# First expert mixture: slot placement cut into sixteen pieces beside the second shared expert, and the first two experts' rows gathered there

## The chip, the cores and the metric

The kernel runs on one core of one Trainium2 chip. The metric is the device time of one launch in microseconds (us). In the profile PE is TensorE (matmuls), PEld its weight loads, DVE is VectorE, ACT is ScalarE, POOL is GpSimd and SP is SyncE. SP and POOL also issue DMA transfers; the indirect ones (a scatter or a gather by a list of row numbers) are all issued by POOL.

## The reference, cut to what matters

Two layers are computed on x of 4 x 1024 tokens by 256 features. Each layer is a cross attention followed by a mixture of experts; the change touches only the first layer's mixture:

```python
logits = flat @ gate_w                                   # 4096 tokens x 16 experts
scores = softmax(logits) + gate_b
_, topi = top_k(scores, 2)                               # first and second pick of a token
capacity = ceil(4096 * 2 / 16 * 1.25)                    # 640 slots per expert
def per_expert(gid, w1, w3, w2):
    match = topi == gid
    w_tok = sum(where(match, weights, 0.0), -1)
    vals, idx = top_k(where(match.any(-1), w_tok, -inf), capacity)
    return idx, swiglu(flat[idx], w1, w3, w2) * where(valid, vals, 0)[:, None]
out = zeros.at[idxs].add(ys) + mean over 2 shared experts of swiglu(flat, sw1, sw3, sw2)
```

An expert takes at most 640 of the tokens that picked it, those of the highest logits. Which tokens those are does not depend on the shared experts, and the shared experts need no routing.

## The kernel before

Tokens lie as 32 tiles of 128. The program is a row of blocks; at the end of each block all five engines meet at a barrier. The blocks around the change are, in order:

1. `normalise` writes the normalised rows to `xn_rows` in DRAM and makes the logits; `route0` makes both picks and a sort key per token and expert.
2. `shared_expert` with e = 0. A *unit* is one of the 4 chunks of hidden features for one block of 512 tokens; there are 8 blocks q of 4 chunks m, so 32 units u. For each unit PE runs 24 matmuls: 12 make the two hidden halves (`hidden`, lines 1170 to 1172), 12 multiply back to 256 outputs (`back`, lines 1340 to 1342). ACT takes the SiLU (line 1271) and the high half of the product (line 1263); DVE multiplies (`sh_gated`, line 1299), forms the low half (`sh_g_lo`, line 1284) and at the third unit of each block adds the previous block's result to `x_sb` (`add`, line 1290). PE's order is hidden of unit u+1, then back of unit u-1. Back of a block's first unit waits for `y_added`, since the four result banks `yb` are used again. In this block DVE also runs one step of a 32-step bit search per unit for each expert's threshold (lines 859 to 873).
3. `take`: DVE marks the chosen tokens and ranks them. Two prefix sums over tokens go over PE (lines 1030 to 1035) and a scan on DVE (line 1016).
4. `slots0`: DVE turns ranks into a slot number for each pick (lines 1150 to 1164): `r["slot"]`, `r["scatter"]` and `r["weight"]`.
5. `shared_expert` with e = 1: no search. POOL meanwhile clears the table `slot_token` in DRAM, scatters the token numbers to their slots with 64 indirect DMAs (32 tiles x 2 picks, line 1252), and reads the finished table back as `slot_ids` (line 1256).
6. `routed_experts`: SP loads expert weights into `ex_stage`, ACT and DVE split them (`ex_w_hi` line 1461, `ex_w_lo` line 1515). POOL gathers an expert's 640 rows into `ex_rows` with 5 indirect DMAs (line 1429); `ex_rows` has two halves, for experts of even and odd number. PE turns the rows (`ex_tb`, line 1564, in three groups), ACT and DVE split them (`ex_x_hi` line 1465, `ex_x_lo` line 1519), and then PE starts the first hidden layer `ex_h`. ACT and DVE do the three weight pieces ahead of the three row groups.

`Steps.then` issues an instruction and makes DVE wait for its end, so DVE's chains in `take` and `slots0` run one at a time.

Of the kernel before, what the change touches and what calls it, by code (L numbers as in the profile page):

```python
# [17 lines left out]
P = 128  # L18
# [1114 lines left out]

def slots0(nc, logits, first, second, chosen, rank, r):

    with ExitStack() as c2:
        sb2 = lambda n, s, d=F32: c2.enter_context(nc.sbuf_tensor(n, s, d))
        t1 = sb2("pick_chosen", [P, TT, E0])
        t2 = sb2("pick_value", [P, TT, E0])
        kept = sb2("kept", [P, 2, TT])  # L1140
        slot = sb2("slot_f32", [P, 2, TT])
        step_s = c2.enter_context(nc.semaphore("slots_step"))
        te = lambda t: t[:, :, :].rearrange("p e t -> p t e")
        with nc.Block() as block:
            @block.vector
            def _(dve):
                step = Steps(dve, step_s)

                for e in range(E0):
                    ins = dve.tensor_scalar(rank[:, e, :], rank[:, e, :], float(e * CAP0), None, ALU.add)  # L1150
                    step.done(ins)
                step.wait()
                for j, pick in enumerate((first, second)):
                    step.then(dve.tensor_tensor(t1[:, :, :], pick[:, :, :], te(chosen), ALU.mult))
                    step.then(dve.tensor_reduce(kept[:, j, :], t1[:, :, :], AX.X, ALU.add))
                    step.then(dve.tensor_tensor(t2[:, :, :], t1[:, :, :], logits[:, :, :], ALU.mult))
                    step.then(dve.tensor_reduce(r["weight"][:, j, :], t2[:, :, :], AX.X, ALU.add))
                    step.then(dve.tensor_tensor(t2[:, :, :], t1[:, :, :], te(rank), ALU.mult))
                    step.then(dve.tensor_reduce(slot[:, j, :], t2[:, :, :], AX.X, ALU.add))
                step.then(dve.tensor_copy(r["slot"][:, :, :], slot[:, :, :]))  # L1160

                step.then(dve.tensor_scalar(kept[:, :, :], kept[:, :, :], -1.0, -2.0 * SLOTS0, ALU.add, ALU.mult))
                step.then(dve.tensor_tensor(kept[:, :, :], kept[:, :, :], slot[:, :, :], ALU.add))
                step.then(dve.tensor_copy(r["scatter"][:, :, :], kept[:, :, :]))

# [15 lines left out]
class SharedWeights:  # L1181

    def __init__(self, nc, ctx, io):
# [5 lines left out]
        self.stage = sb("sh_stage", [P, 2, 1024])  # L1191
        self.loaded = [sem(f"sh_loaded{i}") for i in range(2)]
        self.hi_done, self.lo_done = sem("sh_w_hi_done"), sem("sh_w_lo_done")
# [19 lines left out]

def shared_expert(nc, io, cst, x_sb, xh, xl, ws, e, th, table, ids, scatter, sw):

# [7 lines left out]
    with ExitStack() as ctx:  # L1223
# [5 lines left out]
        hb = [ctx.enter_context(nc.psum_tensor(f"sh{e}_h{i}", [P, 2, 512], F32)) for i in range(2)]  # L1229
        yb = [ctx.enter_context(nc.psum_tensor(f"sh{e}_y{i}", [P, 512], F32)) for i in range(4)]  # L1230
        h_made = sem("h_made")
# [12 lines left out]
        with nc.Block() as block:  # L1244
            if e == 1:
                @block.gpsimd
                def _(pool):
                    pool.dma_start(table.rearrange("(p c) o -> p (c o)", p=P), cst["zero"][:, 0:SLOTS0 // P]).then_inc(zeroed, 16)
                    pool.wait_ge(zeroed, 16)
                    for t in range(TT):  # L1250
                        for j in range(2):
                            pool.indirect_dma_start(out=table, out_offset=bass.IndirectOffsetOnAxis(ap=scatter[:, j, t:t + 1].bitcast(U32), axis=0),
                                                    in_=cst["token"][:, t:t + 1], in_offset=None, bounds_check=SLOTS0 - 1,
                                                    oob_is_err=False).then_inc(scattered, 16)
                    pool.wait_ge(scattered, 16 * 2 * TT)
                    pool.dma_start(ids[:, :, :], table.rearrange("(e p j) o -> p e (j o)", p=P, j=NT0)).then_inc(read, 16)
                    pool.wait_ge(read, 16)

            @block.scalar
            def _(act):  # L1260
# [13 lines left out]

                block_(0)
                with act.Fori(1, NB) as q:
                    block_(q)
# [3 lines left out]
            def _(dve):  # L1281
# [4 lines left out]
                def add(q):  # L1286
                    dve.wait_ge(y_made, q + 1)
                    for j in range(4):
                        dst = x_sb[:, bass.ds(q * 4 + j, 1), :].rearrange("p a d -> p (a d)")
                        ins = dve.scalar_tensor_tensor(out=dst, in0=yb[j][:, 0:D], scalar=1.0 / NE, in1=dst, op0=ALU.mult, op1=ALU.add)  # L1290
# [19 lines left out]
                block_(0)  # L1310
                with dve.Fori(1, NB - 1) as q:
                    block_(q)
# [5 lines left out]
            def _(pe):  # L1318
# [13 lines left out]
                def back(u, q, m):  # L1332
# [5 lines left out]
                    for j in range(4):  # L1338
                        c = slice(j * P, (j + 1) * P)
                        pe.matmul(yb[j][:, 0:D], gh[:, m, c], ws.hi[:, e, 2, w], start=m == 0, stop=False)  # L1340
                        pe.matmul(yb[j][:, 0:D], gh[:, m, c], ws.lo[:, e, 2, w], start=False, stop=False)
                        ins = pe.matmul(yb[j][:, 0:D], gl[:, m, c], ws.hi[:, e, 2, w], start=False, stop=m == HC - 1)
                    if m == HC - 1:
                        ins.then_inc(y_made, 1)

                def block_(q, last=False):
                    for m in range(HC):
# [5 lines left out]
                        if searching:  # L1353
                            pe.wait_ge(gated, u + 1)
                            th.total(pe, u, total(m))
                        if m:
                            back(u - 1, q, m - 1)
                        elif due(q):
                            back(u - 1, q - 1, HC - 1)

                hidden(0, 0, 0)
                block_(0)
                with pe.Fori(1, NB - 1) as q:
                    block_(q)
# [3 lines left out]

def routed_experts(nc, io, ident, xn_rows, ids, y_rows, sw, following):

# [8 lines left out]
    with ExitStack() as ctx:  # L1379
# [4 lines left out]
        wl = sb("ex_w_lo", [P, 2, 3, 1024], F32R)  # L1384
        xr = sb("ex_rows", [P, 2, NT0, D])
        xh = sb("ex_x_hi", [P, 2, KD, CAP0], F32R)
# [21 lines left out]
        with nc.Block() as block:  # L1408
# [17 lines left out]
            def _(pool):  # L1426
# [5 lines left out]

                y_t = y_rows.rearrange("(e p j) d -> e p j d", p=P, j=NT0)
                for a, b in unused:
# [1235 lines left out]
def build(nc, io, out):  # L2670
    with ExitStack() as ctx:
# [18 lines left out]
        with ExitStack() as c2:  # L2690
            r = slot_arrays(nc, c2, 2)
            with ExitStack() as c3:
                logits = c3.enter_context(nc.sbuf_tensor("logits", [P, TT, E0], F32))
                ids = c3.enter_context(nc.sbuf_tensor("slot_ids", [P, E0, NT0], I32))
                with ExitStack() as c4:
# [3 lines left out]
                    ws = SharedWeights(nc, c4, io)  # L2699
                    first, second = sb("first_expert", [P, TT, E0]), sb("second_expert", [P, TT, E0])  # L2700
# [3 lines left out]
                    shared_expert(nc, io, cst, x_sb, xh, xl, ws, 0, th, table, ids, r["scatter"], sw0)  # L2704
                    take(nc, cst, th, key, E0, CAP0, chosen, rank)
                    slots0(nc, logits, first, second, chosen, rank, r)
                    shared_expert(nc, io, cst, x_sb, xh, xl, ws, 1, th, table, ids, r["scatter"], sw0)
                inputs = ContextInputs(nc, c3, io)
                routed_experts(nc, io, ident, xn_rows, ids, y_rows, sw0, inputs)
                sb = lambda n, s, d=F32: c3.enter_context(nc.sbuf_tensor(n, s, d))  # L2710
# [41 lines left out]
```

## Time and profile before

| | value |
|---|---|
| median of 3 runs | 2782.74 us (2782.66 to 2790.05) |
| profiled execution's own time | 2781.93 us |
| its span in the profile | 2780.1 us |
| busy share of the span | PE 81%, DVE 68%, ACT 44%, POOL 13% |
| shared expert 0 (1204.5 to 1395.3 us) | PE busy nearly throughout |
| `take` and `slots0` (1395.6 to 1429.9 us) | mostly DVE alone |
| shared expert 1 (1429.9 to 1568.2 us) | PE busy nearly throughout |
| start of the routed experts (1568.2 to 1592.2 us) | PE mostly idle |

Busy shares are averages over all stages; the rows further below are of single stages. Positions are us from the start of the span.

### The profile page before, as it was taken

How to read it: one execution, taken by the hardware profiler on the slowest of the kernel's cores; microseconds unless marked ns; L12 is line 12 of the kernel's file. 1: busy time of each engine (PE TensorE's matmuls, PEld its weight loads, DVE VectorE, ACT ScalarE, POOL GpSimd, SP SyncE). 2: the span in 40 equal slices, each digit the busy share in tenths (PEclk: the TensorE clock that was granted, in tenths of full speed). 3: DMA queues.
4: the chain of work that ended last, by engine and by line, in shares of the span. 5: the costliest groups of instructions: out<-in, count | busy, mean ns of one | idle time of the engine just before them, and what ended most of it. 6: DMA issues, size and time to landing. Idle time of an engine off the chain costs nothing. (4 is left out here: it accounts for less than half of the span.)

```text
span 2780.1 us, 39117 instructions
## 1 busy us (share of the span) xinstructions
PE 2264.5 (81%) x13112; PEld 1637.2 (59%) x13113; DVE 1894.0 (68%) x3490; ACT 1222.5 (44%) x2912; POOL 370.5 (13%) x390
## 2 busy tenths in 40 slices
PE   4899999999999998468859699999556777741697
PEld 3555555555555555357748599999333444431576
DVE  6888888888788877675553355555566888788333
ACT  3544544455444443221112255555456777731132
POOL 0000000000000000020037222221542011000243
PEclk8999999999999999778879899999777999975799
DMA  3666666666666667200000434442683212042231
GB/s 100 145 148 154 149 149 144 153 148 151 144 141 149 154 151 168 86 31 0 0 1 1 91 121 131 132 125 76 124 189 72 44 26 46 1 159 83 63 94 57
DMA packets 133251, 284.94 MB, mean 102 GB/s; under 512 B 28776, under 2 KB 67675, under 8 KB 133100
## 3 DMA queue, kind: packets, MB, share of 16 engines
q1 hardware_dynamic: 114903, 238.21, 35.9%
q0 software_dynamic: 16464, 44.18, 6.7%
q8 instruction: 83, 1.36, 0.2%
q10 hardware_dynamic: 1733, 0.64, 0.1%
q14 instruction: 68, 0.56, 0.1%
HBM read 87.90 MB, written 37.09 MB: 45 GB/s over the span
## 5 line engine op out<-in xcount | busy, mean ns | idle before, releaser
L457 ACT ACTIVATE probs<-tile,neg_max 128x1178 f32<-128x1178 f32 x256 | 318.8, 1246 | 473.2 <-DVE neg_max L546 473.2
L546 DVE TENSOR_REDUCE neg_max<-tile 128x1 f32<-128x1178 f32 x256 | 351.5, 1373 | 159.1 <-PE tile L293 158.9
L333 PE MATMUL out_acc<-probsT,v_pair 128*64 128x256 f32 (+1 forms) x2560 | 383.1, 399 | 28.8 <-DMA probsT<-probs_blocks 28.7
L555 DVE STREAM_TRANSPOSE probs_blocks<-probs 128x1152 f32<-128x1152 f32 x256 | 341.9, 1336 | 0.0
L292 PE MATMUL tile<-k_high_low,q_high_twice 128*128 128x512 f32 (+1 forms) x768 | 289.9, 378 | 7.4 <-ACT probs L457 7.4
L293 PE MATMUL tile<-k_high_low,q_low 128*128 128x512 f32 (+1 forms) x768 | 251.3, 357 | 0.0
L333 PEld LDWEIGHTS out_acc<-probsT,v_pair 128*64 128x64 f32 (+1 forms) x2560 | 141.8, 135 | 163.5 <-issue 84.9
L292 PEld LDWEIGHTS tile<-k_high_low,q_high_twice 128*128 128x128 f32 x768 | 145.2, 189 | 118.9 <-issue 89.9
L2084 ACT ACTIVATE c_exps<-c_s,c_neg_max 128x154 f32<-128x154 f32 x512 | 192.8, 405 | 31.5 <-DVE c_neg_max L2131 29.3
L1271 ACT ACTIVATE sh_gated<-sh_h 128x512 f32<-128x512 f32 x64 | 38.3, 599 | 283.9 <-PE sh_h L1172 283.9
L1532 DVE TENSOR_TENSOR ex_gated<-ex_gated,ex_h 128x256 f32<-128x256 f32 (+1 forms) x128 | 62.3, 487 | 146.4 <-ACT ex_gated L1489 146.4
L1170 PE MATMUL ex_h<-ex_x_hi,ex_w_hi 128*128 128x384 f32 (+1 forms) x512 | 159.5, 312 | 1.0 <-DVE ex_x_lo L1519 1.0
L293 PEld LDWEIGHTS tile<-k_high_low,q_low 128*128 128x128 f32 x768 | 146.6, 191 | 23.3
L1171 PE MATMUL ex_h<-ex_x_lo,ex_w_hi 128*128 128x384 f32 (+1 forms) x512 | 159.4, 311 | 0.0
L1172 PE MATMUL ex_h<-ex_x_hi,ex_w_lo 128*128 128x384 f32 (+1 forms) x512 | 159.2, 311 | 0.0
L1051 POOL MEMSET ones<- 128x128 f32 x1 | 0.2, 204 | 1127.5 <-POOLq L205 1127.5
L1170 PE MATMUL sh_h<-xT_hi,sh_w_hi 128*128 (+1 forms) x256 | 106.1, 414 | 46.6 <-PEq L1089 29.3
L2210 PE MATMUL c_s<-keys_stack,q_stack 97*128 97x308 f32 (+1 forms) x256 | 72.5, 367 | 70.4 <-ACT c_exps L2084 48.8
L1489 ACT ACTIVATE ex_gated<-ex_h 128x256 f32<-128x256 f32 (+1 forms) x128 | 56.1, 438 | 167.6 <-PE ex_h L1172 167.6
L2131 DVE TENSOR_REDUCE c_neg_max<-c_s 128x4 f32<-128x616 f32 x128 | 100.9, 793 | 28.7 <-PE c_s L2210 28.7
L2210 PEld LDWEIGHTS c_s<-keys_stack,q_stack 97*128 97x128 f32 x256 | 40.4, 197 | 128.6 <-ACT c_exps L2084 95.3
L2084 ACT ACTIVATION_READ_ACCUMULATOR c_exps<-c_s,c_neg_max 128x1 f32 x512 | 113.3, 221 | 0.0
(442 smaller groups left out, 5488.6 us busy)
## 6 DMA issues: line engine op xcount, KB each, us to landing
probsT<-probs_blocks SPq DMA_DIRECT2D x768, 144.0 KB, 3.7
probsT<-probs_blocks SPq DMA_DIRECT2D x256, 160.0 KB, 3.0
ex_stage<-in_L_ffn_ew SPq DMA_DIRECT2D x48, 512.0 KB, 3.8
y_rows<-ex_y POOLq DMA_DIRECT2D x16, 640.0 KB, 3.2
q_stack<-q_hi SPq DMA_DIRECT2D x16, 512.0 KB, 8.7
w_stage<-in_L_ffn_W SPq DMA_DIRECT2D x16, 512.0 KB, 3.9
x_sb<-in_x SPq DMA_DIRECT2D x4, 1024.0 KB, 13.8
xn_rows<-ln_rows SPq DMA_DIRECT2D x8, 512.0 KB, 2.9
```

What stands on the lines that cost most here:

```text
L292: pe.matmul(dst[:, a:a + n], qh[:, (t // 2) % 2, h, q], k1[:, par, h, a:a + n], start=True, stop=False)
L293: ins = pe.matmul(dst[:, a:a + n], ql[:, (t // 2) % 2, h, q], k1[:, par, h, a:a + n], start=False, stop=True)
L333: ins = pe.matmul(outp[h * DH:(h + 1) * DH, 0:256], v[0:rows(c), (t // 4) % 2, c, h * DH:(h + 1) * DH], pT[0:rows(c), t % 2, :, c, 2 * h:2 ...
L457: act.activation(probs[:, n % PROBS, 0:KEYS], tile[(5 * t + j) % 2][:, 0:KEYS], ACT.Exp, bias=neg_max[:, t % 2, j:j + 1], accum_out=sums[: ...
L546: dve.tensor_reduce(neg_max[:, t % 2, j:j + 1], tile[(5 * t + j) % 2][:, 0:KEYS], AX.X, ALU.max, negate=True).then_inc(maxed, 1)
L555: dve.transpose(pb[:, t % 2, :, 0:KC - 1, j, :].rearrange("p b c r -> p c b r"), probs[:, n % PROBS, 0:(KC - 1) * P].rearrange("p (c b r) ...
L1170: pe.matmul(out, w_hi, x_hi, start=first, stop=False)
L1171: pe.matmul(out, w_hi, x_lo, start=False, stop=False)
L1172: return pe.matmul(out, w_lo, x_hi, start=False, stop=last)
L2084: ins = act.activation(exps_sb[:, n, h, :], st[n % 2][:, h // 2, (h % 2) * S:(h % 2 + 1) * S], ACT.Exp, bias=neg[:, par, col], accum_out=s ...
L2131: dve.tensor_reduce(neg[:, par, n * 4:n * 4 + 4], st[n % 2][:, :, 0:2 * S].rearrange("p q (h s) -> p q h s", h=2), AX.X, ALU.max, negate=T ...
L2210: ins = pe.matmul(st[n % 2][:, q, 0:2 * S], qs[:, par, pair, n * P:(n + 1) * P], k, start=True, stop=True)
```

## The change

`take` and `slots0` are no longer called in the first mixture. A class `Placement` holds the same work as a Python generator for DVE and one for PE. Shared expert 1 now has its first 16 units written out (four blocks; the loop covers blocks 4 to 6), and after each unit's own work each engine takes the next piece from its generator: on DVE after `sh_g_lo`, on PE between hidden of the next unit and back of the previous one. DVE's pieces 0 to 6 replace `take` (with 640 x expert number added in one operation where `slots0` had 16), 7 and 8 make the first pick's slots, 9 and 10 the second pick's, 11 to 14 the weights; piece 15 is empty. PE's matmuls stand at units 1, 2 and 5. To free two PSUM banks for the prefix sums, the four results `yb` share two banks. POOL scatters the 32 tiles of the first pick once `ready` is 1 and those of the second once it is 2. After it has read `slot_ids`, POOL issues the ten gathers of experts 0 and 1 in the same block; `routed_experts` begins its own with expert 2. `ex_rows` is therefore allocated earlier, and the shared experts' weight staging uses its room.

```diff
+    def vector(self, dve, banks):
...
+        def tile_prefix(n):
+            dve.wait_ge(self.totalled, n)
+            step.then(dve.tensor_copy(a[:, :, :], tiles[:, :].rearrange("p (e t) -> p e t", t=TT)))
+            step.then(dve.tensor_tensor_scan(flat(rank[:, :, :]), self.cst["keep"][:, :], flat(a[:, :, :]), 0.0, ALU.mult, ALU.add))
...
+        yield
+        dve.wait_ge(self.counted, 3)
+        tile_prefix(3)
+        yield
...
+        for j, pick in enumerate((self.first, self.second)):
+            step.then(dve.tensor_tensor(self.t1[:, :, :], pick[:, :, :], te(chosen), ALU.mult))
+            step.then(dve.tensor_reduce(self.kept[:, j, :], self.t1[:, :, :], AX.X, ALU.add))
+            yield
+            step.then(dve.tensor_tensor(self.t1[:, :, :], self.t1[:, :, :], te(rank), ALU.mult))
+            step.then(dve.tensor_reduce(self.slot[:, j, :], self.t1[:, :, :], AX.X, ALU.add))
...
+            dve.tensor_copy(r["scatter"][:, j, :], self.kept[:, j, :]).then_inc(self.ready, 1)
+            yield
...
-                    for t in range(TT):
-                        for j in range(2):
+                    for j in range(2):
+                        pool.wait_ge(placement.ready, j + 1)
+                        for t in range(TT):
                             pool.indirect_dma_start(out=table, out_offset=bass.IndirectOffsetOnAxis(ap=scatter[:, j, t:t + 1].bitcast(U32), axis=0),
...
                     pool.wait_ge(read, 16)
+                    for e_ in range(2):
+                        for j in range(NT0):
+                            pool.indirect_dma_start(out=xr[:, e_, j, :], out_offset=None, in_=xn_rows,
+                                                    in_offset=bass.IndirectOffsetOnAxis(ap=ids[:, e_, j:j + 1].bitcast(U32), axis=0)
+                                                    ).then_inc(sw[3 + e_], 16)
...
+                        if placement is not None and isinstance(u, int):
+                            next(placing, None)
...
-                gather(0)
-                gather(1)
-                pool.wait_ge(turned, 3)
-                gather(2)
```

**DVE, from the end of shared expert 0 on.** Before, the last `x_sb` adds are followed by a barrier and the chain of `take`:

```order
L1290 SCALAR_TENSOR_TENSOR x_sb<-sh_y,x_sb 128x256 [waits sh0_y_made]
L1290 SCALAR_TENSOR_TENSOR x_sb<-sh_y,x_sb 128x256 x3
L1244 UNCONDITIONAL_BRANCH
L1000 UNCONDITIONAL_BRANCH [waits barrier_Pool_Activation_PE_DVE_SP_release]
L1005 TENSOR_TENSOR chosen<-router_key,threshold 128x512
L1006 TENSOR_REDUCE count_part<-chosen 128x16 [waits take_step]
```

In the change the same place leads into shared expert 1; here are units 0 and 1 with their pieces:

```order
L1367 SCALAR_TENSOR_TENSOR x_sb<-sh_y,x_sb 128x256 x3
L1312 UNCONDITIONAL_BRANCH
L1357 UNCONDITIONAL_BRANCH [waits barrier_Pool_Activation_PE_DVE_SP_release]
L1376 TENSOR_TENSOR sh_gated<-sh_gated,sh_h 128x512 [waits sh1_silu]
L1172 TENSOR_TENSOR chosen<-router_key,threshold 128x512
L1173 TENSOR_REDUCE count_part<-chosen 128x16 [waits pl_step]
L1174 TENSOR_TENSOR at_least<-router_key,threshold 128x512
L1376 TENSOR_TENSOR sh_gated<-sh_gated,sh_h 128x512 [waits sh1_silu]
L1361 TENSOR_TENSOR sh_g_lo<-sh_gated,sh_g_hi 128x512 [waits sh1_g_hi_done]
```

The two blocks of DVE work and their barriers are gone from between the shared experts, and their operations stand behind `sh_gated` and `sh_g_lo` of the units.

**DVE at units 5 and 6 of shared expert 1 in the change.** Piece 5 waits for the second prefix sum (`pl_totalled`), and the adds of block 0, which free the result banks for block 1, stand behind it:

```order
L1376 TENSOR_TENSOR sh_gated<-sh_gated,sh_h 128x512 [waits sh1_silu]
L1361 TENSOR_TENSOR sh_g_lo<-sh_gated,sh_g_hi 128x512 [waits sh1_g_hi_done]
L1165 COPY pl_prefix_sum<-sh_beside 128x512 [waits pl_totalled,pl_counted]
L1166 SCALAR_TENSOR_TENSOR slot_rank<-keep,pl_prefix_sum 128x512 [waits pl_step]
L1367 SCALAR_TENSOR_TENSOR x_sb<-sh_y,x_sb 128x256 [waits sh1_y_made,pl_step]
L1367 SCALAR_TENSOR_TENSOR x_sb<-sh_y,x_sb 128x256 x3
```

On PE the same unit has, after hidden of unit 6, the two matmuls of that prefix sum and then back of unit 4, the first of block 1:

```order
L1239 MATMUL sh_h<-xT_hi,sh_w_lo 128x512
L1229 MATMUL sh_beside<-chosen,before 128x512 [waits pl_counted]
L1230 MATMUL sh_beside<-chosen,ones 128x512
L1422 MATMUL sh_y<-sh_w_hi,sh_g_hi 128x256 [waits sh1_y_added,sh1_g_lo_done,sh1_g_hi_done]
L1423 MATMUL sh_y<-sh_w_lo,sh_g_hi 128x256
```

So back of unit 4 waits for the adds, the adds for the scan, and the scan for the matmuls just ahead of that back. Before, at that place, nothing stood between hidden and back.

**POOL from the scatter on.** Before:

```order
L1252 DMA slot_token<-token,slot_or_beyond 10240x1 [waits software_dma0_0]
L1252 DMA slot_token<-token,slot_or_beyond 10240x1 x63
L1256 DMA slot_ids<-slot_token 128x16x5 [waits software_dma0_1]
L1244 UNCONDITIONAL_BRANCH [waits software_dma0_2]
L1425 UNCONDITIONAL_BRANCH [waits barrier_Pool_Activation_PE_DVE_SP_gather]
L1435 ISA x2
L1429 DMA ex_rows<-xn_rows,slot_ids 128x256 x10
```

And in the change (L1321 is the scatter, L1329 the gather of the first two experts, L1515 that of the later ones):

```order
L1321 DMA slot_token<-token,slot_or_beyond 10240x1 [waits pl_slots_ready,software_dma0_0]
L1321 DMA slot_token<-token,slot_or_beyond 10240x1 x31
L1321 DMA slot_token<-token,slot_or_beyond 10240x1 [waits pl_slots_ready]
L1321 DMA slot_token<-token,slot_or_beyond 10240x1 x31
L1325 DMA slot_ids<-slot_token 128x16x5 [waits software_dma0_1]
L1329 DMA ex_rows<-xn_rows,slot_ids 128x256 [waits software_dma0_2]
L1329 DMA ex_rows<-xn_rows,slot_ids 128x256 x9
L1312 UNCONDITIONAL_BRANCH
L1511 UNCONDITIONAL_BRANCH [waits barrier_Pool_Activation_PE_DVE_SP_gather]
L1515 DMA ex_rows<-xn_rows,slot_ids 128x256 [waits ex_turned]
```

The scatter now waits for the placement, and the ten gathers stand ahead of the barrier that ends the block instead of behind it.

## Rows read from the trace of the kernel before

**Rows 1.** Busy time of shared expert 1: bounds, length, each engine's busy us (instructions), PEclk, DMA.
```profile
1429.90:1568.20 138.30, 135.91 (x768) 119.39 (x768) 52.08 (x96) 35.88 (x64) 70.30 (x66) 0.99 0.02 1
```

**Rows 2.** Timeline around `take` and `slots0`: start, duration, engine, line, [idle before].
```profile
1393.87 1.42 DVE L1290 SCALAR_TENSOR_TENSOR x_sb<-sh_y,x_sb 128x256 f32<-128x256 f32 x4 [2.39 <-PE sh_y L1342]
...
1429.18 0.20 DVE L1164 CAST slot_or_beyond<-kept 128x64 int32<-128x64 f32 x1
1429.91 0.76 PE L1170 MATMUL sh_h<-xT_hi,sh_w_hi 128*128 128x512 f32 x1 [16.94 <-PEq L1144]
```

**Rows 3.** Timeline within `take` and `slots0`.
```profile
1404.08 1.22 DVE L1016 TENSOR_TENSOR_SCAN slot_rank<-keep,prefix_sum 128x512 f32<-128x512 f32 x1
...
1409.18 2.07 PE L1034 MATMUL within<-chosen,before 128*128 128x512 f32 x2 [5.87 <-DVE chosen L1024]
1411.05 1.91 PE L1035 MATMUL tile_totals<-chosen,ones 128*128 128x512 f32 x2
...
1418.44 1.03 DVE L1154 TENSOR_TENSOR pick_chosen<-first_expert,chosen 128x512 f32<-128x512 f32 x1
```

**Rows 4.** Timeline of shared expert 1: PE's hidden and back, a SiLU on ACT.
```profile
1437.18 0.39 PE L1170 MATMUL sh_h<-xT_hi,sh_w_hi 128*128 128x512 f32 x1
...
1439.90 0.28 PE L1340 MATMUL sh_y<-sh_w_hi,sh_g_hi 128*128 128x256 f32 x1
...
1441.33 0.40 PE L1170 MATMUL sh_h<-xT_hi,sh_w_hi 128*128 128x512 f32 x1
...
1498.69 0.60 ACT L1271 ACTIVATE sh_gated<-sh_h 128x512 f32<-128x512 f32 x1 [3.14 <-PE sh_h L1172]
```

**Rows 5.** Timeline of PE: a wait in shared expert 0, and a shorter one elsewhere.
```profile
1260.89 0.55 PE L1340 MATMUL sh_y<-sh_w_hi,sh_g_hi 128*128 128x256 f32 x1 [3.65 <-DVE x_sb L1290]
...
2074.48 0.47 PE L1170 MATMUL cq_p<-cq_xT_hi,cq_q_w_hi 128*128 128x512 f32 x1 [2.54 <-issue]
```

**Rows 6.** Busy time (columns of rows 1): around a short wait, behind longer ones, in a prefix sum.
```profile
1073.60:1080.00 6.40, 4.86 (x30) 3.27 (x32) 4.69 (x7) 2.34 (x3) 0.00 (x0) 1.00 0.48 119
2075.20:2078.60 3.40, 3.40 (x9) 2.62 (x9) 0.46 (x1) 1.32 (x2) 0.00 (x0) 0.51 0.60 189
1260.90:1266.10 5.20, 5.20 (x18) 4.67 (x19) 1.04 (x2) 0.00 (x0) 0.00 (x0) 0.50 0.00 0
1409.20:1413.00 3.80, 3.76 (x4) 1.15 (x4) 0.00 (x0) 0.00 (x0) 0.00 (x0) 0.50 0.00 0
```

**Rows 7.** Timeline of POOL's scatters, with one DVE operation.
```profile
1433.21 1.05 POOL L1252 DMA_INDIRECT slot_token<-token,slot_or_beyond  x1 [2.09 <-DMA slot_token<-zero_ids]
...
1449.77 0.69 DVE L1284 TENSOR_TENSOR sh_g_lo<-sh_gated,sh_g_hi 128x512 fp32r<-128x512 f32 x1
1450.01 1.30 POOL L1252 DMA_INDIRECT slot_token<-token,slot_or_beyond  x1 [0.30 <-issue]
...
1519.78 0.98 POOL L1252 DMA_INDIRECT slot_token<-token,slot_or_beyond  x1 [0.30 <-issue]
1523.00 1.22 POOL L1256 DMA_DIRECT2D slot_ids<-slot_token  x1 [2.25 <-DMA slot_token<-token,slot_or_beyond]
```

**Rows 8.** DMA issues: what, queue, count, size, us from issue to landing.
```profile
slot_ids<-slot_token POOLq DMA_DIRECT2D x1, 40.0 KB, 4.3
```

**Rows 9.** Timeline of the routed experts' start.
```profile
1568.22 1.40 SPq L1417 DMA_DIRECT2D ex_stage<-in_L_ffn_ew  x3
1569.53 1.01 POOL L1429 DMA_INDIRECT ex_rows<-xn_rows,slot_ids  x1 [45.30 <-issue]
...
1576.87 1.23 DVE L1515 TENSOR_TENSOR ex_w_lo<-ex_stage,ex_w_hi 128x1024 fp32r<-128x1024 f32 x1 [0.80 <-ACT ex_w_hi L1461]
...
1581.73 0.95 POOL L1429 DMA_INDIRECT ex_rows<-xn_rows,slot_ids  x1 [0.30 <-issue]
...
1587.22 0.69 DVE L1519 TENSOR_TENSOR ex_x_lo<-ex_tb,ex_x_hi 128x512 fp32r<-128x512 f32 x1 [9.12 <-ACT ex_x_hi L1465]
...
1592.21 0.55 PE L1170 MATMUL ex_h<-ex_x_hi,ex_w_hi 128*128 128x256 f32 x1 [1.02 <-DVE ex_x_lo L1519]
```

More of the change, by code:

```diff
@@ L1131, in _ @@
                 ws.low(pool)
[L1134 to L1142, printed above, removed]
-        te = lambda t: t[:, :, :].rearrange("p e t -> p t e")
[L1144 to L1164, printed above, removed]
@@ L1211, in low, with shared_expert @@
                                ALU.subtract).then_inc(self.lo_done, 1)
-def shared_expert(nc, io, cst, x_sb, xh, xl, ws, e, th, table, ids, scatter, sw):
+def shared_expert(nc, io, cst, x_sb, xh, xl, ws, e, th, table, ids, scatter, sw, placement=None, xn_rows=None, xr=None):
     NB = TOK // 512
@@ L1229, in shared_expert @@
         hb = [ctx.enter_context(nc.psum_tensor(f"sh{e}_h{i}", [P, 2, 512], F32)) for i in range(2)]
-        yb = [ctx.enter_context(nc.psum_tensor(f"sh{e}_y{i}", [P, 512], F32)) for i in range(4)]
+        yb = ctx.enter_context(nc.psum_tensor(f"sh{e}_y", [P, 2, 512], F32)).rearrange("p b (h d) -> p (b h) d", h=2)
+        banks = [ctx.enter_context(nc.psum_tensor(f"sh{e}_beside{i}", [P, 512], F32)) for i in range(2)]
         h_made = sem("h_made")
@@ L1273, in block_ @@
                             g_high(u - 1, (m - 1) % HC)
-                block_(0)
-                with act.Fori(1, NB) as q:
+                for q in range(written):
+                    block_(q)
+                with act.Fori(written, NB) as q:
                     block_(q)
@@ L1289, in add @@
                         dst = x_sb[:, bass.ds(q * 4 + j, 1), :].rearrange("p a d -> p (a d)")
-                        ins = dve.scalar_tensor_tensor(out=dst, in0=yb[j][:, 0:D], scalar=1.0 / NE, in1=dst, op0=ALU.mult, op1=ALU.add)
+                        ins = dve.scalar_tensor_tensor(out=dst, in0=yb[:, j, :], scalar=1.0 / NE, in1=dst, op0=ALU.mult, op1=ALU.add)
                     ins.then_inc(y_added, 1)
@@ L1309, in _ @@
                     th.count(dve, 0)
-                block_(0)
-                with dve.Fori(1, NB - 1) as q:
+                if placement is not None:
+                    placing = placement.vector(dve, banks)
+                for q in range(written):
+                    block_(q)
+                with dve.Fori(written, NB - 1) as q:
                     block_(q)
@@ L1355, in block_ @@
                             th.total(pe, u, total(m))
+                        if placement is not None and isinstance(u, int):
+                            next(placing, None)
                         if m:
@@ L1359, in block_ @@
                             back(u - 1, q - 1, HC - 1)
+                if placement is not None:
+                    placing = placement.tensor(pe, banks)
                 hidden(0, 0, 0)
-                block_(0)
-                with pe.Fori(1, NB - 1) as q:
+                for q in range(written):
+                    block_(q)
+                with pe.Fori(written, NB - 1) as q:
                     block_(q)
@@ L2704, in build @@
                     shared_expert(nc, io, cst, x_sb, xh, xl, ws, 0, th, table, ids, r["scatter"], sw0)
-                    take(nc, cst, th, key, E0, CAP0, chosen, rank)
-                    slots0(nc, logits, first, second, chosen, rank, r)
-                    shared_expert(nc, io, cst, x_sb, xh, xl, ws, 1, th, table, ids, r["scatter"], sw0)
+                    placement = Placement(nc, c4, cst, th, key, logits, first, second, chosen, rank, r)
+                    shared_expert(nc, io, cst, x_sb, xh, xl, ws, 1, th, table, ids, r["scatter"], sw0, placement, xn_rows, xr)
                 inputs = ContextInputs(nc, c3, io)
-                routed_experts(nc, io, ident, xn_rows, ids, y_rows, sw0, inputs)
+                routed_experts(nc, io, ident, xn_rows, ids, y_rows, sw0, inputs, xr)
                 sb = lambda n, s, d=F32: c3.enter_context(nc.sbuf_tensor(n, s, d))
```

88 lines of the change are left out of this document (80 added, 8 removed).

## The prediction

> **What bounds the kernel now.** I first read the page's 40 slices for stages where no engine is busy, then the busy time of stretches and the timeline around them. Four stretches follow each other here. Shared expert 0 ends with DVE's adds at 1393.87 + 1.42 = 1395.29, and shared expert 1 starts on PE at 1429.91 [rows 2]. Between the two lie 34.6 us in which PE runs ten short matmuls, at the end idle for 16.94 us: `take` and `slots0` are one DVE chain, and nothing covers it. Shared expert 1 is bound by PE: 135.91 busy of 138.3 us at a granted clock of 0.99, with DVE busy 52 and POOL 70 [rows 1]. POOL's scatter in it ends long before PE (it reads `slot_ids` at 1523.00 [rows 7], the stage ends at 1568.2), so it costs nothing today. The routed experts then need 1592.21 - 1568.22 = 24.0 us until the first `ex_h` [rows 9]. The last expert weights are split at 1576.87 + 1.23 = 1578.10, but the first row group is split from 1587.22 on: the gathers, issued from 1569.53 to 1582.7, are the late part. The reader is to see three things: an uncovered DVE chain, a stage with DVE and POOL to spare, and a wait for rows.
>
> **What the change removes.** The path goes from 1395.29 to 1592.21, and all of it before and after can stay as it is. The 34.6 us shrink to one barrier: the last DVE operation ended at 1429.38 and PE began 0.53 us later [rows 2], so shared expert 1 starts at 1395.82. DVE's 50 operations become 42 in pieces of at most 2.7 us. Which engine ends the longer stage must be worked out for both candidates.
>
> **When the first pick's slots are ready.** They come at the end of piece 8. Unit 8 begins when its hidden layer is done; PE has by then run 9 hidden layers of 1439.90 - 1437.18 = 2.72 us and 6 backs of 1.43 us [rows 4], 33.1 us. To that come:
>
> - PE's prefix sums in units 1, 2 and 5. A pair of 512-wide matmuls took 1409.18 to 1412.96 = 3.78 us at a granted clock of 0.50, the 1.2 GHz level [rows 3, 6]. No row shows it at 2.4 GHz; the bounds are half of it, 1.89, and 3.78. PE has been busy without a break, so I take 1.89, twice, and 0.14 for the small one: 3.9 us.
> - The wait at unit 5. Back of unit 4 waits for `x_sb` adds that stand behind piece 5, and piece 5 waits for the matmul just ahead of that back. PE then idles for a copy (0.72 with its step), the scan (1.22 and a step of 0.03), the adds (1.42) and three handovers of some 0.1 us: 3.6 us [rows 2, 3]. That is what the search does to PE in shared expert 0, 3.65 us at seven such places [rows 5]. Behind it PE ran 5.2 us at a granted clock of 0.50 [rows 6], the 1.2 GHz level, which loses 2.6 us more. Together 6.2 us.
> - The start. PE will have idled some 2.0 us (its last back ends just ahead of the adds). In one stretch of 6.4 us PE was idle for 1.5 and the clock stayed at 1.00; behind a wait of 2.54 us it was 0.51 for 3.4 us, which loses 1.7 [rows 5, 6]. 2.0 lies between, so I take half, 0.9, and keep 0 and 1.7 as ends.
> - Unit 8 itself: SiLU 0.60 [rows 4], `sh_gated` and `sh_g_lo` 0.69 each (the second in [rows 7]), then the piece: 1.07 (1.03 and a step [rows 3]), 0.72, and four small operations of some 0.22 each (the last one, 0.20, in [rows 2]): 4.7 us with handovers.
>
> Sum 33.1 + 3.9 + 6.2 + 0.9 + 4.7 = 48.8 us, so POOL may scatter at 1395.8 + 48.8 = 1444.6. The second pick is ready two units later and the first 32 scatters take over 40 us, so it makes nobody wait.
>
> **POOL from there.** Its 64 scatters began from 1433.21 to 1519.78, 86.6 us [rows 7]. 63 steps of 0.98 + 0.30 would be 80.6; the other 5.9 are scatters stretched like that of 1450.01, which took 1.30 and began while DVE ran `sh_g_lo`, an operation with both inputs in SBUF [rows 7]. The pieces 9 to 14 add six such operations on DVE, four of 1.03 and two of 0.69. At one scatter each, stretched by the same 0.32, that is 2.0 us; the ends are 0 and their whole length, 5.5 us. I take 2.0, since the stretched row is the only price shown. Then the read of `slot_ids` begins 3.2 us after the last scatter [rows 7] and lands in 4.3 [rows 8], and ten gathers take 1581.73 + 0.95 - 1569.53 = 13.2 us [rows 9]. From the first scatter that is 86.6 + 2.0 + 3.2 + 4.3 + 13.2 = 109.3 us. With 0.1 to start, POOL is through at 1554.0, and the next stage's first load follows some 0.3 us later, at 1554.3. The block does not wait for the gathers to land, only for their issue.
>
> The Trainium skill bears on the 2.0 (SBUF — State Buffer, Who interferes with whom). It says that a DVE instruction with two SBUF inputs contends with a GpSimd instruction that reads SBUF, and that the loser is blocked for the whole instruction. If each of the six blocked a scatter in full, the term would be 5.5 in place of 2.0 and the time 3.5 us longer, by an estimate from that section.
>
> **PE's end.** PE needs what it needed, 138.3 us [rows 1], and 3.9 + 6.2 of the above. At units 9 and 13 it waits for the adds again. From the end of the unit's hidden layer PE wants the banks after a back and a hidden, 1.43 + 2.72 = 4.15 us; DVE has them free after 2.0 for the unit, 1.8 or 1.1 for the piece and 1.5 for the adds, at 5.3 or 4.6. I count 1.2 and 0.5; the idle 1.5 us above left the clock alone [rows 6]. 150.2 us end at 1546.0, with the barrier. So POOL, which had 42 us to spare, becomes the engine that ends the stage, 8.3 us behind PE. The stage's end moves from 1568.22 to 1554.3: 13.9 us earlier.
>
> **The routed experts' start.** The rows of expert 0 are the first five of the ten gathers and lie in `ex_rows` by then, so PE turns the first group at once, ACT splits it behind its weights, and DVE comes to it when its weight work ends, 1578.14 on the old clock instead of 1587.22. From there the other groups and the first `ex_h` follow as before, 5.0 us later [rows 9]. That saves 9.1 us. The weights' loads had the gathers beside them and will have fewer, so they come no later. The bounds are 0 (weights last as late as the rows did) and 9.1 and some tenths.
>
> **The sum.** 13.9 + 9.1 = 23.0 us. The profiled execution took 2781.93 us, 0.8 below the median: 2781.9 - 23.0 = 2758.9 us. The rest of the program is untouched. The result's two shared banks cost nothing: PE already writes one bank three times in a row, and DVE reads them only after `y_made`. Units written out run at the loop's pace: the hidden and the back of rows 4 are of block 0, which is written out already [rows 4].
>
> **The rivals.**
>
> - *PE ends the stage.* If the slots came early enough, or the scatters ran faster, the stage would end at 1546.0 and the time would be 2781.9 - 22.2 - 9.1 = 2750.6. It needs POOL to gain 8.3 us, but the scatter's floor of 1.28 gives back at most 5.9 + 2.0. 6 in 100.
> - *The slots come late and the scatters are held more.* With the matmuls at 3.78 (3.8 more), the start at 1.7 (0.8 more) and six holds of full length (3.5 more) the time is 2767.0. Two of three unknown prices at their upper ends would do for 2763. 13 in 100.
> - *The rows are there but the start is no shorter*, since weights or the next layer's inputs on SP's queue take their place: 2758.9 + 9.1 = 2768.0. Against it: the weights were split 9.1 us ahead of the first rows even beside ten gathers. 5 in 100.
> - *Slower: POOL is held by DVE at nearly every issue.* The pieces put two-input operations where DVE was idle, and ahead of a POOL that is now last, each hold counts. Some 18 of the 74 scatters and gathers are already held, so the other 56 would have to lose 0.41 us each to eat the 23.0; at 0.45 the time is 2784. But a single hold in the rows is 0.32, and after piece 14 DVE's load is what it was, so this asks for a hold beyond what a scatter has shown. 3 in 100.
>
> The page named above gives this last rival its reason, since by it a hold lasts as long as DVE's instruction; the rows agree as far as they go, with 1.30 against 0.98.
>
> **How the numbers follow.** My forecast, 2752 to 2766 with POOL last, has 70 in 100; the rivals have 6, 13, 5 and 3; another 3 are for a change within 0.3% (8.3 us, about what a measurement of this kernel can tell from no change), by several small losses. Faster by more than that: 0.94. The range runs from PE's end, less 1.6 us of the slow start that is within its 138.3, to the late cases and 1 us beyond: 2749 to 2769.
>
> **What would show it.** PE's first matmul of shared expert 1 about 0.5 us after the last adds; one PE wait of 3.6 us at unit 5 with a clock near 0.5 behind it, smaller ones at units 9 and 13; the first scatter some 49 us into the stage; a mean scatter step near 1.4; POOL's tenth gather as the last work before the barrier, some 8 us behind the last `x_sb` adds; the first `ex_h` about 15 us after the first weight load, with DVE's weights and not a gather ahead of it. I would be wrong if PE or DVE waited on each other in most units, if scatters took 1.7 us, or if the gathers' landing held PE at the start of the routed experts.

## The result, and the profile after

The changed kernel takes 2768.5 us (median of 7 runs, 2766.0 to 2773.6) against 2783.7 for the kernel before, measured beside it (7 runs, 2780.3 to 2790.1). The ratio is 0.9946, 95% interval 0.9934 to 0.9958: by it the kernel is 15.0 us faster, between 11.7 and 18.4. The prediction was 23.0 us faster. The profiled execution of the changed kernel took 2771.68 us with a span of 2769.9 us; in it the first `ex_h` comes at 1578.79 instead of 1592.21 [rows 9], 13.4 us earlier. The two profiled executions differ by 10.3 us in all: behind the first `ex_h`, in blocks that the change does not touch, the changed one took 1191.1 us and the one before 1187.9. In the other seven traces this rest takes between 1186.5 and 1193.9, so the breakdown below stops at the first `ex_h`.

Busy time of stretches of the changed kernel (columns of [rows 1]): the stage's first microseconds, a pair of prefix sums, the time behind the wait at unit 5, and PE's whole stage.

```profile
1395.60:1399.40 3.80, 3.80 (x10) 2.98 (x11) 0.00 (x0) 0.00 (x0) 0.73 (x1) 0.55 0.03 11
1424.10:1426.20 2.10, 1.97 (x6) 0.61 (x4) 0.03 (x1) 1.11 (x2) 0.00 (x0) 1.00 0.00 0
1429.70:1435.00 5.30, 5.29 (x22) 4.75 (x23) 3.05 (x5) 0.00 (x0) 0.00 (x0) 0.68 0.00 0
1395.60:1543.90 148.30, 142.46 (x778) 122.34 (x778) 75.93 (x134) 35.84 (x64) 72.16 (x67) 0.98 0.02 2
```

The timeline of PE in the same run (start, duration, engine, line, [idle before <- releaser]): the stage's first matmul, the three waits for the adds, the end of the stage, and the start of the routed experts.

```profile
1395.58 0.47 PE L1237 MATMUL sh_h<-xT_hi,sh_w_hi 128*128 128x512 f32 x1 [1.78 <-PEq L1312]
...
1429.71 0.35 PE L1422 MATMUL sh_y<-sh_w_hi,sh_g_hi 128*128 128x256 f32 x1 [3.65 <-DVE x_sb L1367]
...
1449.40 0.36 PE L1422 MATMUL sh_y<-sh_w_hi,sh_g_hi 128*128 128x256 f32 x1 [1.09 <-DVE x_sb L1367]
...
1466.88 0.36 PE L1422 MATMUL sh_y<-sh_w_hi,sh_g_hi 128*128 128x256 f32 x1 [0.43 <-DVE x_sb L1367]
...
1543.61 0.28 PE L1424 MATMUL sh_y<-sh_w_hi,sh_g_lo 128*128 128x256 f32 x1
1564.89 1.08 PE L1648 MATMUL ex_tb<-ident,ex_rows 128*128 128x128 f32 x4 [20.99 <-PEq L1312]
...
1578.79 0.55 PE L1237 MATMUL ex_h<-ex_x_hi,ex_w_hi 128*128 128x256 f32 x1 [1.02 <-DVE ex_x_lo L1603]
```

The timeline of POOL: the first scatter, the longest one with the DVE operation that it met, the last, the read of `slot_ids`, the first and the tenth gather.

```profile
1445.33 1.05 POOL L1321 DMA_INDIRECT slot_token<-token,slot_or_beyond  x1 [48.55 <-DVE slot_or_beyond L1207]
...
1450.37 1.11 DVE L1202 TENSOR_TENSOR pl_pick_chosen<-pl_pick_chosen,slot_rank 128x512 f32<-128x512 f32 x1
1450.83 1.51 POOL L1321 DMA_INDIRECT slot_token<-token,slot_or_beyond  x1 [0.30 <-issue]
...
1533.47 0.98 POOL L1321 DMA_INDIRECT slot_token<-token,slot_or_beyond  x1 [0.30 <-issue]
1539.27 1.22 POOL L1325 DMA_DIRECT2D slot_ids<-slot_token  x1 [4.82 <-DMA slot_token<-token,slot_or_beyond]
1543.61 1.01 POOL L1329 DMA_INDIRECT ex_rows<-xn_rows,slot_ids  x1 [3.12 <-DMA slot_ids<-slot_token]
...
1555.00 0.95 POOL L1329 DMA_INDIRECT ex_rows<-xn_rows,slot_ids  x1 [0.30 <-issue]
```

DVE's last adds of the two shared experts and its last weight and first row split, then SP's first weight load of the routed experts:

```profile
1393.84 1.42 DVE L1367 SCALAR_TENSOR_TENSOR x_sb<-sh_y,x_sb 128x256 f32<-128x256 f32 x4 [2.40 <-PE sh_y L1424]
...
1543.93 1.42 DVE L1367 SCALAR_TENSOR_TENSOR x_sb<-sh_y,x_sb 128x256 f32<-128x256 f32 x4 [2.48 <-PE sh_y L1424]
...
1572.66 1.23 DVE L1599 TENSOR_TENSOR ex_w_lo<-ex_stage,ex_w_hi 128x1024 fp32r<-128x1024 f32 x1 [0.21 <-ACT ex_w_hi L1545]
1573.81 0.68 DVE L1603 TENSOR_TENSOR ex_x_lo<-ex_tb,ex_x_hi 128x512 fp32r<-128x512 f32 x1
```

```profile
1564.84 1.40 SPq L1503 DMA_DIRECT2D ex_stage<-in_L_ffn_ew  x3
```

The reader is to see a hole. PE and DVE are done at 1545.35, POOL issues its last gather at 1555.00 and is through at 1555.95, and yet the next stage begins only at 1564.84. From 1555.95 on no row of any engine lies in it; PE's row only says that it idled 20.99 us until the block ended (L1312 is the block's end).

What fills it is an instruction that the views leave out, the DRAIN with which POOL ends its part of a block. In the trace's records it stands from 1543.80 to 1564.60, longer than the gathers that it overlaps, and its end is 8.6 us after the last issue. In the kernel before it ended at 1532.97, 8.7 us after the end of the read of `slot_ids` (1523.00 + 1.22 [rows 7]), and cost nothing, since PE and DVE worked on to 1568.

The same records hold the control. At the ends of `take` and `slots0`, where POOL had issued no transfer and had nothing else to do, its DRAIN lasted 0.03 us. The barriers that could be read in the kernel before, 0.53 us at the end of `slots0` [rows 2] and some 0.3 us at the end of shared expert 1, were of this kind or had POOL's DRAIN long behind them, so neither shows what POOL's transfers add.

### The profile page after: what moved, and what is told of

Its sections match the earlier page's. It is cut to its first block and busy times, and to the rows that moved or that the text cites. A ratio compares the mean times of both kernels' runs of the same rounds, so it can differ in the third digit from the quotient of the medians.

```text
span 2769.9 us, 39008 instructions
## 1 busy us (share of the span) xinstructions
PE 2279.5 (82%) x13112; PEld 1646.3 (59%) x13113; DVE 1894.4 (68%) x3482; ACT 1221.7 (44%) x2912; POOL 370.1 (13%) x390
```

## The experiments

Three theories were put against each other. D: this closing step ends 8.7 us after POOL's last issue, whatever that was. L: it ends some 3.3 us after the last transfer has landed. B: the 8.9 us belong to the barrier or to the next block, and not to POOL's transfers. The first load is given from the start of the last adds of shared expert 0, since executions differ by up to 4 us ahead of that point: 174.35 us before (1568.22 - 1393.87), 171.00 in the changed kernel.

**All ten gathers back at the routed experts' start.**

```diff
-                    for e_ in range(2):
-                        for j in range(NT0):
-                            pool.indirect_dma_start(out=xr[:, e_, j, :], ...
...
+                gather(0)
+                gather(1)
                 gather(2)
```

> The changed kernel with the ten gathers of experts 0 and 1 back at the start of the routed experts; the placement stays beside shared expert 1. In the profile of the changed kernel POOL's last gather issue ends at 1555.95 us, its rows have landed at 1561.44, and the first expert weight load is issued at 1564.84. Theory D (exit price): POOL passes the barrier at a block's end only some 8.7 us after the end of its last DMA issue, whatever that transfer is. Then the read of slot_ids, whose issue ends near 1540.5, sets the barrier: first weight load near 1549.4, first ex_h 24 us later near 1573.4, 5.4 us ahead of the changed kernel. Rival L (landing): POOL leaves some 3.3 us after its last transfer has landed: first load near 1546.8. Rival B (the 8.9 us belong to the barrier or to the next block and not to POOL's DMA): they follow the last x_sb adds at 1545.4, first load near 1554.

Measured: 2766.1 us (4 runs), ratio 0.9925 (0.9908 to 0.9941). POOL's read of `slot_ids`, SP's first load and the first `ex_h`, from three timelines:

```profile
1537.78 1.23 POOL L1325 DMA_DIRECT2D slot_ids<-slot_token  x1 [4.39 <-DMA slot_token<-token,slot_or_beyond]
```
```profile
1547.82 1.39 SPq L1498 DMA_DIRECT2D ex_stage<-in_L_ffn_ew  x3
```
```profile
1572.21 0.55 PE L1237 MATMUL ex_h<-ex_x_hi,ex_w_hi 128*128 128x256 f32 x1 [1.02 <-DVE ex_x_lo L1600]
```

The adds began at 1392.74, so the load comes 155.1 us on, where D gives 155.6, L 153.0 and B 160.2. The routed start is back at 24.4 us. Giving up the ten early gathers costs 10.4 us there and brings the load 15.9 us sooner, so they were worth less than the barrier that they held open. In the time of the whole kernel this does not stand clear: the intervals of the two ratios overlap.

**Only expert 0's five gathers beside the shared expert.**

```diff
-                    for e_ in range(2):
+                    for e_ in range(1):
...
+                gather(1)
                 gather(2)
```

> The changed kernel with the five gathers of expert 0 kept in shared expert 1 and the five of expert 1 at the start of the routed experts. D: the fifth gather's issue ends near 1549.7, so the first weight load comes near 1558.6. L: its rows land at 1553.7, so the load comes near 1557.1. B: no change from 1564.8 less the five gathers' 6.3 us is told apart from D only by e1 and e3. The first ex_h follows 14 us after the load as in the changed kernel, near 1572.6, 6.2 us ahead of it, if expert 1's rows are not late; they are asked for some 16 us into the block, and if they land later PE waits there by a few us.

Measured: 2762.9 us (4 runs), ratio 0.991 (0.989 to 0.993).

```profile
1558.08 1.39 SPq L1503 DMA_DIRECT2D ex_stage<-in_L_ffn_ew  x3
```
```profile
1573.94 0.55 PE L1237 MATMUL ex_h<-ex_x_hi,ex_w_hi 128*128 128x256 f32 x1 [1.02 <-DVE ex_x_lo L1604]
```

The adds began at 1395.64, so the load comes at 162.4, 2.3 us sooner than D had it and 0.8 sooner than L. POOL's last gather is issued at 1550.11 + 0.96; the DRAIN ends 6.8 us later, not 8.7. D does not hold here. The start takes 15.9 us, 1.9 more than with ten gathers.

**The kernel before with one more transfer behind the last adds.** POOL clears the slot table once more, which nobody reads.

```diff
                     pool.wait_ge(read, 16)
+                    pool.wait_ge(y_added, NB)
+                    pool.dma_start(table.rearrange("(p c) o -> p (c o)", p=P), cst["zero"][:, 0:SLOTS0 // P]).then_inc(zeroed, 16)
```

> The kernel before with one DMA more: POOL clears the slot table in DRAM once again, after the last x_sb adds of shared expert 1 (near 1568.0 us), and leaves the block without waiting for it; nothing reads the table any more, and the wait for it stands at the end of the routed experts. Its issue took 0.73 us earlier in the block and its landing 2.0. D: the exit price by itself, first weight load near 1568.8 + 8.9 = 1577.7, 9.5 us later than before, and the kernel 9.5 us slower. L: landing near 1570.0 and 3.3 us, first load near 1573.5, 5.3 us slower. B: only the issue, 0.9 us.

Measured: 2790.9 us (10 runs), ratio 1.0018 (1.0007 to 1.0029), so 2 to 8 us slower.

```profile
1570.17 0.60 POOL L1259 DMA_DIRECT2D slot_token<-zero_ids  x1 [44.08 <-DVE x_sb L1292]
```
```profile
1576.56 1.40 SPq L1419 DMA_DIRECT2D ex_stage<-in_L_ffn_ew  x3
```

The load is 181.06 us behind the adds' start at 1395.50, 6.7 us later than in the kernel before. A lone issue of 0.60 us at the end of a block is enough to hold every engine back, so B falls. But 6.7 lies between L's 5.3 and D's 9.5: neither was right as put.

**The adds ahead of the placement piece.** In the written units of shared expert 1, DVE adds the result of the block before behind its second unit's gating, before that unit's piece, instead of in the third.

```diff
+                        early = placement is not None and isinstance(u, int) and u < HC * written
-                        if m == 2 and due(q):
+                        if m == 2 and due(q) and not early:
                             add(q - 1)
...
                             g_low(u - 1, (m - 1) % HC)
+                        if m == 1 and due(q) and early:
+                            add(q - 1)
```

> The changed kernel with the x_sb adds of blocks 0 to 2 moved, within shared expert 1's written units, from the start of the block's third unit to its second unit ahead of the placement piece. This tests the wait at unit 5 that the prediction counted. If the piece ahead of the adds makes PE wait, the waits of 3.65, 1.09 and 0.43 us at units 5, 9 and 13 go, with the slow clock behind the first (1.7 us): the first scatter comes some 5.3 us earlier, near 44.4 us into the stage, and so does POOL's end and the first weight load, near 1559.5. Rival: the pieces, now later, make PE wait for sh_gated instead, and the first scatter moves by less than 1 us.

Measured: 2762.1 us (4 runs), ratio 0.9916 (0.9899 to 0.9932). Who PE waited for in this stage (in total, times, longest), and POOL's first scatter:

```profile
PE sh_h L1237 <- PEq L1312: 1.8, 1, 1.8
PE sh_y L1425 <- ACT sh_g_hi L1339: 0.7, 1, 0.7
```
```profile
1437.50 1.05 POOL L1321 DMA_INDIRECT slot_token<-token,slot_or_beyond  x1 [43.12 <-DVE slot_or_beyond L1207]
```

The waits for `x_sb` are gone, and the first scatter comes 44.3 us into the stage (first matmul at 1393.16) instead of 49.7. So the wait at unit 5 with the slow clock behind it was worth 5.4 us, and most of it passed through POOL: the first load comes 166.5 us behind the adds' start (1391.42) instead of 171.0. PE's stage takes 141.0 us instead of 148.3, 7.3 less for waits of 5.2.

**POOL waits for the gathers itself.** From the DRAINs so far a fourth theory, C, was formed: 5.5 us when nothing is in flight any more, and otherwise until 3.0 to 3.5 us after the last packet. Waiting for the landing ahead of it must then make the stage longer.

```diff
+                    for k in range(2):
+                        pool.wait_ge(sw[3 + k], 16 * NT0)
```

> The changed kernel, with POOL waiting at the end of its program until the ten gathers have landed. Times from the first matmul of shared expert 1, where the changed kernel has its last issue end at +160.4, its last gather landed at +165.6 and its first weight load at +169.3. Theory C (the runs so far taken together: POOL's closing stretch lasts about 5.5 us when nothing is in flight any more, and otherwise ends 3.0 to 3.5 us after the last packet): the closing stretch begins only at about +165.9 and the load moves 2.0 to 2.5 us later, to about +171.5. Theory D (8.7 us after the last issue, whatever has landed): load unmoved at +169.3. Theory L (3 to 3.5 us after the landing, in every case): load unmoved at +169.3, or up to 0.4 earlier. Total within 3 us of the changed kernel in all three.

Measured: 2768.7 us in its one run.

```profile
1565.47 1.39 SPq L1505 DMA_DIRECT2D ex_stage<-in_L_ffn_ew  x3
```

The first matmul stood at 1393.01, so the load comes at +172.5: C's direction, with 3.2 us where it had 2.0 to 2.5. D and L, which put it at +169.3, fall, as far as one run can tell. From the records of all traces (us; "waited" where POOL's program waits for the landing):

```
kernel                     last issue ends  last packet ends   DRAIN ends
before                     1524.23          1526.49 (waited)   1532.97
changed                    1555.96          1561.15            1564.60
gathers back               1539.00          1541.15 (waited)   1547.59
five gathers               1551.07          1554.60            1557.84
late transfer              1570.77          1571.60            1576.32
adds ahead                 1548.89          1554.25            1557.70
POOL waits for gathers     1553.03          1558.42 (waited)   1565.24
```

Behind gathers that are not waited for, the DRAIN ends 3.2 to 3.5 us after the last packet. Behind a landing that POOL has waited for, it lasts 5.45, 5.45 and 6.28 us from its own start (1527.52, 1542.13 and 1558.96). The late transfer, which lands soon, ends it 5.55 us after its issue. What goes with the longer one is the number of transfers that POOL issued in the block. In all nine traces, the length of each DRAIN of POOL that begins when everything has landed follows this number:

```
transfers of POOL in the block   DRAIN (us)
66                               5.45
76                               6.28
80                               6.59
86                               7.08 to 7.09
91                               7.49
96                               7.89 (once 8.00)
```

That is 0.081 us for each. The rows of 96, 91 and 86 are the end of the routed experts, from which the change and its variants move ten or five gathers away. Packets do not order the rows: the 80 transfers had 5120, the 86 had 5664, but the 76 only 2608. By this C's 5.5 us was the price of 66 transfers, and 76 cost 0.8 more, which is about what C missed. No run was made to vary the number alone. The SP row follows 0.23 to 0.24 us after each DRAIN that ends last: that much of the predicted barrier was right.

**Two kernels that combine these.** The first has the adds a unit earlier in both shared experts (in shared expert 0 they go ahead of the search step), pieces 3 and 4 in one unit, and five gathers. The second has the adds too, the pieces apart, and no gather in the block.

```diff
+                        early = searching or isinstance(u, int) and u < HC * written
...
-        yield
...
-                yield
...
-                    for e_ in range(2):
+                    for e_ in range(1):
```

> The changed kernel with three edits: the adds of the residual stand a unit earlier, ahead of the placement piece or of the search step, in both shared experts; placement pieces 3 and 4 share one unit; only expert 0's five gathers stay beside shared expert 1. Theory C: first scatter +39.5 us from the first matmul of shared expert 1, last issue ends at +144.6, last packet +148.1, first load +151.7 (the changed kernel +169.3), first routed hidden matmul +167.6. In shared expert 0 the seven waits of 3.65 us (25.4 us in all) go; with the slow clock behind each, at the rate at which the same edit paid in shared expert 1 (7.3 us for waits of 5.2), 36 us; so shared expert 0 gives 25 to 36 us, and the total is about 2713 to 2724 us. Rival: the search step, which DVE then does later by the adds' 1.42 us, becomes what PE waits for, and shared expert 0 gives under 5 us: total 2745 to 2750.

> The changed kernel with the adds a unit earlier in both shared experts, and all ten gathers back at the routed experts' start; pieces 3 and 4 apart. Theory C: POOL waits for the ids to land and its closing stretch is 5.5 us: first scatter +44.3 us from the first matmul of shared expert 1, first load +147.9, first routed hidden matmul 24.4 us later at +172.3, so 4.7 us later than with merged pieces and five gathers. Shared expert 0 as there: 25 to 36 us, total 2718 to 2729 us; by the rival (search step takes the wait's place) 2749 to 2755 us.

Measured: the first 2716.3 us (4 runs), ratio 0.9747 (0.973 to 0.9763), 70.5 us faster than the kernel before; the second 2719.8 us (4 runs), ratio 0.9768 (0.9752 to 0.9784). Both totals are within what was expected. Timeline of the first: one of PE's waits in shared expert 0, the first matmul of shared expert 1 and the first `ex_h`; then SP's first load.

```profile
1267.30 0.35 PE L1423 MATMUL sh_y<-sh_w_hi,sh_g_hi 128*128 128x256 f32 x1 [0.53 <-DVE x_sb L1365]
...
1354.76 0.47 PE L1235 MATMUL sh_h<-xT_hi,sh_w_hi 128*128 128x512 f32 x1 [1.78 <-PEq L1310]
...
1524.21 0.55 PE L1235 MATMUL ex_h<-ex_x_hi,ex_w_hi 128*128 128x256 f32 x1 [1.02 <-DVE ex_x_lo L1605]
```
```profile
1506.28 1.39 SPq L1504 DMA_DIRECT2D ex_stage<-in_L_ffn_ew  x3
```

In the first, shared expert 1 starts at 1354.76 instead of 1395.58. Of these 40.8 us 2.1 were there when shared expert 0 began (first matmul at 1201.28 instead of 1203.37), so the two lines moved in shared expert 0 are worth 38.7 us, and by the same reckoning 40.1 in the second kernel: more than the 25 to 36 expected. Seven waits of 3.65 us shrink to 0.53 each, and the granted clock rises, as the stage in the changed kernel and in this one shows (columns of [rows 1]):

```profile
1203.50:1395.40 191.90, 163.04 (x832) 142.99 (x832) 109.98 (x256) 36.96 (x65) 0.00 (x0) 0.86 0.00 0
```
```profile
1201.30:1354.50 153.20, 146.30 (x832) 128.95 (x832) 109.50 (x257) 37.09 (x65) 0.00 (x0) 0.98 0.00 0
```

The load comes 151.5 us into shared expert 1 (expected 151.7), the first `ex_h` 17.9 later (expected 15.9). The second loads at 1501.55, 147.0 us behind its first matmul at 1354.59 (147.9), and its first `ex_h` is at 1525.62, 24.1 later (24.4). The first scatters missed by 1.5 us each, in opposite directions: 41.0 us into the stage (expected 39.5) and 42.7 (44.3). So the first kernel had 1.7 us of its lead from before any gather, and five early gathers and an early end of the block balance: `ex_h` comes 169.5 and 171.0 us into shared expert 1. Ten gathers, as in the changed kernel, had been worse than none: from the last adds of shared expert 0 to `ex_h` it took 185.0 us with them (1578.79 - 1393.84) and 179.5 without (1572.21 - 1392.74).

## Why the prediction was right and where it failed

The direction and the engine that ends the stage held. The range held by luck: 2768.5 lies 0.5 us inside its end of 2769 and outside the 2752 to 2766 that was given 70 in 100, and that end was there for late slots and held scatters, which are not what came. One step failed: **"the next stage's first load follows some 0.3 us later ... The block does not wait for the gathers to land, only for their issue."** It follows 8.9 us later, and the block does wait, through POOL's DRAIN. The gain of 23.0 us breaks down so, in the profiled executions:

- *Start of the stage*: predicted 1395.82, measured 1395.58. The slow start was there: a granted clock of 0.55 in the first 3.8 us, so about 1.7 us lost, the upper end, where 0.9 was taken. That the wait at unit 5 cost 0.8 less than was taken makes up for it by chance.
- *Prefix sums*: in the 2.1 us around the second pair PE was busy for 1.97 at a granted clock of 1.00; 1.89 was taken, and 3.78 [rows 3] had been the other end.
- *Waits at units 5, 9 and 13*: 3.65, 1.09 and 0.43, where 3.6, 1.2 and 0.5 were worked out. Behind the first the clock was 0.68 over 5.3 us, 1.7 lost and not the 2.6 of [rows 6]. Taking the wait away gave 5.4 (predicted 6.2).
- *Slots ready*: 49.7 us into the stage, predicted 48.8; the first scatter at 1445.33, predicted 1444.6.
- *Scatters*: 88.1 us from first to last (1445.33 to 1533.47), so 1.6 us more than the 86.6 of [rows 7]; 2.0 was taken. The Trainium skill (SBUF — State Buffer, Who interferes with whom) has the engine that issues second blocked until the first is done. The trace agrees: each of the 20 scatters that took 1.13 to 1.51 us met a DVE operation with two SBUF inputs that was already running, and ended 0.85 to 0.87 us after that operation's end. The others took 0.98 to 1.05. The longest began at 1450.83, when 0.65 us of the operation of 1450.37 were left, and was held 0.53. The 5.5 estimated in the prediction counted six whole operations; it was too high because a scatter meets only the rest of one, and because the placement's products held two scatters and not six.
- *Read of the slots*: 5.8 us after the last scatter instead of 3.2. The wait for its landing was 4.82 us, against 2.25 [rows 7]. The scatter's packets ended 0.8 us after the end of the last issue in both, so what is longer lies behind the packets. All the kernels with the change show a wait of 4.4 to 4.8 us, the two without it 2.25 and 2.45; what of the change makes it so stays open. It and the smaller terms put POOL's end at 1555.95, 2.0 late.
- *Barrier*: 8.9 instead of 0.3, so 8.6 us. This is the failed step, and most of the missing gain. The prediction named no row for its 0.3, and the barriers that show such a price are ones that did not wait for POOL's DRAIN.
- *Routed start*: 13.95 us from the first load, better than the predicted 15, since with ten gathers landed DVE goes from `ex_w_lo` to `ex_x_lo` with no row to wait for, as foreseen.

So 23.0 - 2.0 - 8.6 + 1.0 gives 13.4, the 1592.21 - 1578.79 of the trace. The median gain of 15.0 lies 1.6 above that, within its interval of 11.7 to 18.4; the single executions differ by more than this behind the first `ex_h`. The rival that PE ends the stage did not come: PE and DVE were through at 1545.35 (predicted 1546.0), 19 us ahead of the next load. That the start gets no shorter, and that DVE holds POOL at nearly every issue, did not come either. Of late slots and held scatters only the slow start came, 0.8 us; the late read of the slots, 2.6 us, was in no rival. The predicted signs also missed one thing: they named the tenth gather as the last work before the barrier, which is so in every view, and the views do not show what still ran.

A row that could have warned was in the trace of before, POOL's last at the end of the kernel:

```profile
2770.90 0.98 POOL L2539 DMA_INDIRECT out_x<-s_y,sorted_place  x1 [0.84 <-DVE s_y L2581]
```

It ends at 2771.88, the span at 2780.1, and in the 8.2 us between them no view has a row: the same hole, at another block's end.

## What to carry to other kernels

The end of a block is not the last issue of its slowest engine. Where POOL has issued transfers, its closing DRAIN waits for them, here until 3.2 to 3.5 us after the last packet of the gathers, and where all had landed it still took 0.08 us for each transfer of the block, 5.5 to 7.9 us. To wait for the landing ahead of it did not help. Hide the DRAIN beneath another engine's work, or issue fewer transfers from POOL in a block that POOL ends; an idle hole at a block's end in which no row lies shows what it costs. Before work is laid beside a matmul stage, put what frees the matmul's banks ahead of it in the other engine's program: the same few lines shortened PE's time by 7 us in one stage and by some 39 in the other.

## What was not expected of the hardware

POOL's DRAIN lasted 5.45 us with nothing in flight, in the kernel before, with the gathers back, and in the second of the last two kernels: 66 transfers each time, and longer where there were more. The clock made a wait of PE cost more than its length. In shared expert 0, seven waits that shrank by 3.12 us each, 21.8 us in all, gave 38.7; the difference of 16.9 is 2.4 for each, near the 2.6 that the stretch behind such a wait lost [rows 6]. PE's busy time for the same 832 matmuls fell by about as much, from 163.04 to 146.30 us. A wait of 0.53 left no such mark: the granted clock of the stage rose from 0.86 to 0.98.
